# Condition rows, first chunk and transfer order at the start of a fused transformer's projection stage

### What is the reference?

```python
emb = silu(_sin_emb(timestep)) @ W_ada + b_ada          # (2, 1024)
scale, shift = split(emb[:, None, :], 2, axis=-1)
x = _ln(src) * (1.0 + scale) + shift
q = (x @ Wq + bq)...; k = (x @ Wk + bk)...; v = (x @ Wv + bv)...
scores = einsum('bhqd,bhkd->bhqk', q / sqrt(HEAD_DIM), k) + attention_bias
scores = where(src_mask, -inf, scores)
...                                                     # softmax, Wo, feed-forward, three more blocks
```

### Which lines change?

The rows of each batch are signalled by themselves: `rows_ready` is raised after batch 0's 16 matmuls and again after batch 1's. VectorE spreads the features before it takes the first chunk's statistics, then works out scale and shift of batch 0 alone, scales and shifts the first chunk tile by tile, with a signal for each tile (`p_first_ready`), on which TensorE's turns and GpSimd's addition wait. Batch 1's scale and shift are worked out behind the turns; a semaphore (`p_rows_read`) keeps the projection's third product from overwriting their PSUM before. The low parts of Wk and Wv move behind that. Of the transfers, `w_ada` goes ahead of the first chunk of x, the mask goes behind Wq's low part, Wq is issued once the time steps and frequencies have landed, and Wk and Wv behind the sigmoid; Wv is loaded into another buffer (`vt`).

```diff
@@ -206,7 +206,8 @@
         ang_ready, sin_ready, sig_ready = k.sem("ang_ready"), k.sem("sin_ready"), k.sem("sig_ready")
         spread_ready, rows_ready, bias_ready = k.sem("spread_ready"), k.sem("rows_ready"), k.sem("p_bias_ready")
         var_ready, sd_ready = k.count("p_var_ready"), k.count("p_sd_ready")
-        xm_ready, xb_ready = k.count("xm_ready"), k.count("xb_ready")
+        xm_ready, xb_ready = k.count("xm_ready", early=-1), k.count("xb_ready")
+        first_ready, rows_read = k.count("p_first_ready"), k.sem("p_rows_read")
         x0_out = k.count("p_x0_out", unit=16)
         tile_turned, hi_ready, lo_ready = k.count("p_tile_turned"), k.count("p_hi_ready"), k.count("p_lo_ready")
         qk_ready, part_hi, part_lo = k.count("qk_ready"), k.count("part_hi"), k.count("part_lo")
@@ -214,7 +215,7 @@
         v_ready, vt_ready = k.count("v_ready"), k.count("vt_ready")
         v_out = k.count("p_v_out", unit=16)
 
-        raw = [xin[:, 1].rearrange("p t n -> p (t n)"), xm[:, 1].rearrange("p t n -> p (t n)"), full[:].rearrange("p j n -> p (j n)")]
+        raw = [xin[:, 1].rearrange("p t n -> p (t n)"), xm[:, 1].rearrange("p t n -> p (t n)"), vt[:].rearrange("p t n -> p (t n)")]
         flat = [[h[:].rearrange("p c n -> p (c n)") for h in pair] for pair in w]
 
         with nc.Block() as block:
@@ -232,10 +233,10 @@
 
                 sp.dma_start(t_raw[:], d["itok_B_34_63"].partition_broadcast(P)).then_inc(emb_in, 16)
                 sp.dma_start(freqs[:], d["freqs"]).then_inc(emb_in, 16)
+                sp.dma_start(w_ada[:], d["L0_cond_W_ada"].rearrange("(c p) n -> p c n", p=P)).then_inc(ada_in, 16)
                 load_x(0)
-                sp.dma_start(w_ada[:], d["L0_cond_W_ada"].rearrange("(c p) n -> p c n", p=P)).then_inc(ada_in, 16)
+                sp.wait_ge(w_lo.sem, w_lo.at(0))
                 load_mask(0)
-                sp.wait_ge(w_lo.sem, w_lo.at(0))
                 load_x(1)
                 for n in range(n_chunks):
                     b, cols = n // NCB, slice(n % NCB * CH, (n % NCB + 1) * CH)
@@ -270,14 +271,19 @@
                 pool.dma_start(bo[:], d["L0_cond_bo"].partition_broadcast(P)).then_inc(bias_in, 16)
                 pool.wait_ge(bias_in, 64)
                 for n in range(n_chunks):
-                    pool.wait_ge(xm_ready.sem, xm_ready.at(n))
+                    if n == 0:
+                        pool.wait_ge(first_ready.sem, first_ready.at(TPC - 1))
+                    else:
+                        pool.wait_ge(xm_ready.sem, xm_ready.at(n))
                     pool.tensor_tensor(xin[:, n % 2], xm[:, n % 2], bo[:].unsqueeze(1).broadcast_to([P, TPC, dim]), ALU.add)\
                         .then_inc(xb_ready.sem, 1)
 
             @block.tensor
             def _(pe):
                 def turn(n, i):
-                    if i == 0:
+                    if n == 0:
+                        pe.wait_ge(first_ready.sem, first_ready.at(i))
+                    elif i == 0:
                         pe.wait_ge(xm_ready.sem, xm_ready.at(n))
                     if n * TPC + i >= 2:
                         pe.wait_ge(lo_ready.sem, lo_ready.at(n * TPC + i - 2))
@@ -292,7 +298,7 @@
                         for c in range(KT):
                             last = pe.matmul(pqk[:, 2 * b + part, :], spread[:, b, c, :], w_ada[:, c, part * dim:(part + 1) * dim],
                                              start=(c == 0), stop=(c == KT - 1))
-                last.then_inc(rows_ready, 1)
+                    last.then_inc(rows_ready, 1)
                 for i in range(TPC):
                     turn(0, i)
                 for n in range(n_chunks):
@@ -302,6 +308,8 @@
                         i = n * NQK + p
                         if n == 0 and p % KT == 0:
                             pe.wait_ge(w_lo.sem, w_lo.at(p // KT))
+                        if i == 2:
+                            pe.wait_ge(rows_read, 1)
                         if i >= 4:
                             pe.wait_ge(part_hi.sem, part_hi.at(i - 4))
                         wh, wl = w[p // KT]
@@ -338,19 +346,23 @@
                     act.wait_ge(tile_turned.sem, tile_turned.at(n * TPC + i))
                     act.activation(xT[n % 2][:, 0, :, i * P:(i + 1) * P], turned[:, i % 2], ACT.Copy).then_inc(hi_ready.sem, 1)
 
-                for i, name in enumerate(("L0_cond_Wq", "L0_cond_Wk", "L0_cond_Wv")):
+                def load_weight(i, name):
                     act.dma_start(raw[i].rearrange("p (c n) -> p c n", c=KT), d[name].rearrange("(c p) n -> p c n", p=P)).then_inc(w_in[i], 16)
+
+                act.wait_ge(emb_in, 32)
+                load_weight(0, "L0_cond_Wq")
                 act.wait_ge(ang_ready, 1)
                 act.activation(sc[:], ang[:], ACT.Sin).then_inc(sin_ready, 1)
                 act.wait_ge(sin_ready, 1)
                 act.activation(sg[:], sc[:], ACT.Sigmoid).then_inc(sig_ready, 1)
+                load_weight(1, "L0_cond_Wk")
+                load_weight(2, "L0_cond_Wv")
                 root(0)
                 for i in range(3):
                     high(i)
                 for i in range(TPC):
                     turned_hi(0, i)
                 act.wait_ge(bias_ready, 1)
-                act.wait_ge(w_lo.sem, w_lo.at(2))
                 for n in range(n_chunks):
                     for p in range(NQK):
                         i = n * NQK + p
@@ -446,7 +458,6 @@
                 dve.tensor_tensor(turns[:], turns[:], e[:], ALU.max)
                 dve.drain()
                 dve.tensor_scalar(ang[:, :, 2:4], turns[:], -1.0, float(np.pi / 2), ALU.mult, ALU.add).then_inc(ang_ready, 1)
-                stats(0)
                 dve.wait_ge(sig_ready, 1)
                 dve.tensor_tensor(feat[:], sc[:], sg[:], ALU.mult)
                 dve.drain()
@@ -454,23 +465,30 @@
                     for c in range(KT):
                         last = dve.tensor_scalar(spread[:, b, c, :], ones[:], feat[:, b, c:c + 1], None, ALU.mult)
                 last.then_inc(spread_ready, 1)
+                stats(0)
                 normalise(0)
                 low(0)
+
+                def condition(b):
+                    dve.wait_ge(rows_ready, b + 1)
+                    dve.scalar_tensor_tensor(out=scale1[:, b, :], in0=pqk[:, 2 * b, :], scalar=1.0, in1=b_ada[:, 0:dim],
+                                             op0=ALU.add, op1=ALU.add)
+                    return dve.tensor_tensor(shift[:, b, :], pqk[:, 2 * b + 1, :], b_ada[:, dim:], ALU.add)
+
+                dve.wait_ge(bias_in, 64)
+                dve.tensor_scalar(b_qk[:, 0, :], b_qk[:, 0, :], q_scale, None, ALU.mult).then_inc(bias_ready, 1)
+                dve.wait_ge(b_ada_in, 16)
+                condition(0)
+                dve.drain()
+                for i in range(TPC):
+                    dve.tensor_tensor(xm[:, 0, i, :], xm[:, 0, i, :], scale1[:, 0, :], ALU.mult)
+                    dve.drain()
+                    dve.tensor_tensor(xm[:, 0, i, :], xm[:, 0, i, :], shift[:, 0, :], ALU.add).then_inc(first_ready.sem, 1)
+                for i in range(TPC):
+                    turned_lo(0, i)
+                condition(1).then_inc(rows_read, 1)
                 low(1)
                 low(2)
-                dve.wait_ge(bias_in, 64)
-                dve.tensor_scalar(b_qk[:, 0, :], b_qk[:, 0, :], q_scale, None, ALU.mult).then_inc(bias_ready, 1)
-                dve.wait_ge(rows_ready, 1)
-                dve.wait_ge(b_ada_in, 16)
-                for b in range(batches):
-                    dve.tensor_tensor(scale1[:, b, :], pqk[:, 2 * b, :], b_ada[:, 0:dim], ALU.add)
-                    dve.tensor_tensor(shift[:, b, :], pqk[:, 2 * b + 1, :], b_ada[:, dim:], ALU.add)
-                dve.drain()
-                dve.tensor_scalar(scale1[:], scale1[:], 1.0, None, ALU.add)
-                scale(0)
-                move(0)
-                for i in range(TPC):
-                    turned_lo(0, i)
                 for n in range(n_chunks):
                     more = n + 1 < n_chunks
                     for p in range(NQK):
```

### What did one profiled run look like?

The page is one execution under the profiler, slowest core; times in us unless marked ns, Lnnn a source line. Parts: engine busy times, 40 slices in busy tenths (PEclk is TensorE's granted clock), DMA queues, the critical chain, the costliest instruction groups (busy, mean ns, idle before and its releaser), DMA issues. The chain is left out here.

```text
span 4186.1 us, 88822 instructions
## 1 busy us (share of the span) xinstructions
PE 4016.1 (96%) x35668; PEld 3255.8 (78%) x35732; DVE 2815.3 (67%) x3671; ACT 2380.0 (57%) x3406; POOL 2378.8 (57%) x987
## 2 busy tenths in 40 slices
PE   6996999999999999999999988999999999999967
PEld 4885888888888788887888877888888888888853
DVE  5664888888888888888888864444344344554436
ACT  3554888888888888887888843223233211311113
POOL 1114999999999899999999702222222011121106
PEclk9997999999999999999999999999999999999988
DMA  5888999999999899998998682001001200210032
GB/s 210 296 285 301 331 345 335 331 339 338 337 334 347 299 339 337 332 347 300 340 334 318 227 275 81 21 27 35 21 21 57 73 21 21 101 38 31 11 115 81
DMA packets 296529, 871.70 MB, mean 208 GB/s; under 512 B 37668, under 2 KB 120612, under 8 KB 227684
## 3 DMA queue, kind: packets, MB, share of 16 engines
q1 hardware_dynamic: 281060, 841.55, 57.0%
q10 hardware_dynamic: 14064, 24.13, 1.7%
q0 software_dynamic: 1168, 3.02, 0.2%
HBM read 759.54 MB, written 109.05 MB: 207 GB/s over the span
## 5 line engine op out<-in xcount | busy, mean ns | idle before, releaser
L640 POOL TENSOR_TENSOR scores<-scores,mask 128x2048 f32<-128x2048 f32 (+1 forms) x512 | 1961.0, 3878 | 125.2 <-DMA scores<-in_fside_Bx16xSxS 124.7
L741 DVE CUSTOM_DVE_ANT_0 scores<-ps_s,scores 128x2048 f32<-128x2048 f32 x512 | 1173.4, 2292 | 243.6 <-PE ps_s L655 145.0
L665 PE MATMUL ps_t<-ident,scores 128*128 128x128 f32 x8192 | 1094.8, 277 | 0.7 <-DVE probsT L748 0.7
L665 PEld LDWEIGHTS ps_t<-ident,scores 128*128 128x128 f32 x8192 | 921.3, 141 | 168.6 <-ACT probsT L775 62.3
L767 ACT ACTIVATE scores<-scores,neg_top 128x2048 f32<-128x2048 f32 x512 | 1027.1, 2006 | 36.4 <-DVE neg_top L741 26.9
L1272 ACT ACTIVATE act_out<-up,b 128x512 f32<-128x512 f32 x256 | 176.1, 688 | 969.2 <-PE up L127 969.0
L655 PE MATMUL ps_s<-keys,queries 96*128 96x512 f32 x2048 | 625.0, 426 | 47.9 <-DMA keys<-scratch_k 18.1
L748 DVE COPY probsT<-ps_t 128x512 f32<-128x512 f32 x1024 | 660.5, 686 | 6.6 <-PE ps_t L665 6.5
L775 ACT ACTIVATE probsT<-ps_t 128x512 f32<-128x512 f32 x1024 | 552.0, 589 | 33.7 <-PE ps_t L665 21.8
L700 PE MATMUL ps_pv<-probsT,values 128*32 128x128 f32 x16384 | 556.6, 276 | 0.9 <-DVE probsT L748 0.9
L700 PEld LDWEIGHTS ps_pv<-probsT,values 128*32 128x32 f32 x16384 | 419.1, 109 | 87.5 <-issue 87.4
(11 more groups left out here) (311 smaller groups left out, 5070.1 us busy)
## 6 DMA issues: line engine op xcount, KB each, us to landing
scores<-in_fside_Bx16xSxS SPq DMA_DIRECT2D x512, 1024.0 KB, 7.2
mask<-scratch_mask SPq DMA_DIRECT2D x128, 512.0 KB, 7.9
queries<-scratch_q SPq DMA_DIRECT2D x384, 64.0 KB, 3.2
keys<-scratch_k SPq DMA_DIRECT2D x96, 256.0 KB, 7.4
scratch_q<-parts SPq DMA_DIRECT2D x64, 256.0 KB, 4.6
scratch_k<-parts SPq DMA_DIRECT2D x64, 256.0 KB, 2.9
scratch_mask<-mask_rows SPq DMA_DIRECT2D x32, 512.0 KB, 5.0
xin<-in_x SPq DMA_DIRECT2D x8, 1024.0 KB, 7.2
```

The costliest lines, as they stand in the source:

```text
L640: pool.tensor_tensor(part, part, mask[:, it % 2, 0:pool_cols(n)], ALU.add).then_inc(masked.sem, 1)
L665: last = pe.transpose(ps_t[:, bank, i * P:(i + 1) * P], scores[:, slot, kt * P:(kt + 1) * P], ident[:])
L741: dve.tensor_tensor_reduce(out=part, in0=ps_s[:], in1=part, scale=-1.0, scalar=-LOW, op0=ALU.add, op1=ALU.min, accum_out=neg_top[:, n % HG ...
```

### What were the times without the change?

| | before |
|---|---|
| time, median of 3 runs | 4188.16 us (4187.79 to 4191.63) |
| profiled execution, own time | 4188.23 us |
| span of the profiled execution | 4186.1 us |
| mean granted TensorE clock | 0.98 |
| TensorE busy | 4016.1 us (96% of the span) |
| VectorE busy | 2815.3 us (67%) |
| ScalarE busy | 2380.0 us (57%) |
| GpSimd busy | 2378.8 us (57%) |
| DMA | 871.70 MB, 208 GB/s on average |

### Faster or slower?

| | before | after |
|---|---|---|
| time, median of 7 runs each | 4189.24 us (4187.71 to 4195.65) | 4176.45 us (4174.18 to 4180.23) |
| profiled execution, own time / span | 4188.23 / 4186.1 us | 4176.41 / 4174.5 us |
| first projection matmul starts | 57.92 us | 42.07 us |
| last store of V is issued (end of the stage) | 340.67 us | 327.50 us |

A forecast was written before the change was run, and what follows sets the result against it. The prediction took the kernel's start as one 57.92 us chain before the first projection matmul, with TensorE gapless behind it. Starting near 41 instead of 57.9 us saves 17 us, giving 4171 us, range 4165 to 4179.

The forecast's parts named there:

- w_ada lands at about 14 to 16 us, the features are spread by 18: Start of the projection: w_ada, 3 MB from 6 us at 400 GB/s, lands by 14 to 16 instead of 26.9 us.
- Batch 0's half is out by 28.2, four tiles are scaled by 35.5: First chunk: TensorE multiplies condition rows from 18.3 to 35.0 us; VectorE meanwhile scales and shifts four tiles by about 35.5.
- The turns end near 41 and the first product starts there: First chunk's turns on TensorE: 5.8 us from first transpose to first projection matmul, from near 35.2 to near 41 us.
- TensorE's idle time of 8.49 us: TensorE's wait after the condition rows, while VectorE scales and shifts the whole first chunk; claimed to go entirely.
- an earlier start should move the end one for one: Behind the first projection matmul TensorE has no gap, so 17 us earlier there moves the stage's end and everything behind.
- The way to the other side: Rival: shared queues land w_ada as late, Wk and Wv later; splits delay first stores; about 4188 us (within 0.2%: 0.07).

### Why was the prediction right, and where it missed?

The prediction was 4171 us, 17 us less than before; measured were 4176.45 us, 12.8 us less by the medians (interval 10.9 to 19.3). The direction and the mechanism held: the start of the first chunk was a chain, and a shorter chain moves everything behind it.

**The main cause.** VectorE could take batch 0's condition rows at 31.05 us instead of 43.64, because batch 0's rows were signalled without batch 1's, and because all rows started earlier: the features were spread before VectorE waited for x, and w_ada was loaded ahead of x. With the statistics put back ahead of the features, the end of the projection stage (the last V store, 340.67 us before the change, 327.50 after) came at 332.99 us; with one signal for both batches as well, at 340.97, and the time was that of the kernel before (ratio 0.9999, 0.9976 to 1.0021). With the new transfers alone it came at 340.97 too, with all but the transfers at 330.81. So the order of work alone is worth 9.9 us, and the transfers 3.3 us more, but only on top of it. Early features and an early w_ada need each other. With the old transfers the rows started at 26.86 us, as before (26.89), although the features were early; there batch 0's signal brought VectorE to them 6.9 us sooner (36.74 us). With the new transfers alone they started at 27.88. What batch 0's signal adds once both are early was not tried: in the changed kernel all rows were out at 33.08 us, only 2 us after VectorE came to them. Split along the chain, the gain is 12.6 us from the earlier rows, 3.3 us from the shorter way between rows and first product (14.28 us before, 11.02 after), less 2.7 us for the clock: 13.2 us. That adds up the same times again and is no test of its own.

**Forecast: w_ada lands at about 14 to 16 us, the features are spread by 18.** w_ada landed at 17.5, the features were out at 13.9. The forecast had only the biases beside w_ada at first, as if Wq started at 10 us, when the time steps and frequencies landed before. In every kernel with the new transfers they landed by 5.9 us, so the angles came 4.1 us earlier and so did Wq's 1 MB, beside w_ada. The two misses cancelled, by luck: the rows started at 17.5 us, where 18.3 was forecast.

**Forecast: Batch 0's half is out by 28.2, four tiles are scaled by 35.5.** The rows were out at about 26.2, the tiles scaled at 37.97. The forecast had not moved x: behind w_ada in its queue, and with the weights on ScalarE's, it landed at 22.8 us instead of 19.0, and VectorE worked from there almost without a pause until the first chunk was scaled. With Wq's load put behind the sigmoid x landed 0.8 us sooner and VectorE's chain moved by the same 0.8. The Trainium skill, "DMA: Bandwidth & Descriptors", section "Issuing engines are not separate DMA queues", says that transfers started by different engines run on the same DMA engines and interleave. The trace agrees: from 12 to 22.8 us transfers that SyncE and ScalarE issued were in flight together, at 393 GB/s on average.

**Forecast: The turns end near 41 and the first product starts there.** It started at 42.07, 15.85 us earlier than before, of 17 forecast. TensorE's idle time of 8.49 us did not go as forecast: pauses of 0.84, 0.71 and 2.77 us were left of it, and the 1.41 us ahead of the first product stayed. Turning began at 33.92 us, before the forecast 35.2, but took 8.15 us to the first product instead of 5.8, as it waited for the tiles; the two partly cancelled.

**Forecast: an earlier start should move the end one for one. This step failed.** 15.85 us at the first product became 13.17 at the stage's end. The granted clock was 0.50 from 38 to 48 us, so the first matmuls of the product followed one another at 0.43 us instead of 0.23 (14 steps took 6.07 us instead of 3.39), and the stage took 285.43 us from there instead of 282.75. Before the change the clock had also fallen, during the 8.49 us of idle time, but was back when the product began. With matmuls put into the pauses it stayed at 1.00 and the stage took 283.04 us, though the fill itself delayed the product to 45.94 us and so gained nothing on the whole. The Trainium skill, "TensorE: Matmul & The Clock Gate", section "What's actually happening", says that the throttled clock is the default and that activity releases it; the trace agrees, with 0.50 after the pauses and 1.00 once the product had run for 6 us. I had read the first product at the full clock in the trace before and had taken that over.

**Behind the stage** the shift held to within the scatter: 13.17 us at its end, 11.6 by the spans of the two traces, 12.8 by the medians. Attention, over the eight traces of this study, took 2032.8 to 2035.4 us without any pattern in what had been changed ahead of it.

**The way to the other side** was that w_ada would land as late as before and the gain be used up. It landed 9.4 us earlier; and even with the old transfers, which bring it at 26.9 us, 9.9 us of the stage's gain stayed. Nor did the later splits hold anything up: they were done at 47.6 us, and behind the first product TensorE waits for nothing up to the end of the stage.

### What carries over to other kernels?

Before a start-up chain is shortened, write down for each link what it waits for, transfers included, and move every transfer that is reordered: what is put first delays what is put behind it. Transfers issued in the order of use pay only if the instructions that use them stand in that order too. And count the clock: an engine that works earlier but in pieces may run its next stretch at the half clock, so the time from the new start is not the time from the old one.

### What did the runs show of the hardware?

- Whether the clock falls does not follow from the pauses alone. Two of the kernels had almost the same turns, with pauses of 1.07 and 1.41 us: in one trace of each, one kept 1.00 and the other was at 0.50 from 50 to 52 us.
- An f32 matmul of 512 columns is two records in the trace (13 added matmuls made 26 of them), 0.43 us apart at the full clock; counted by records, its cost is taken at half its size.
- The first records of the condition rows are 0.85 us apart, twice as far, although the windows view shows a clock of 1.00 there. In the kernel after, the step falls to 0.43 us at 20.9 us, and the trace's first record of the clock, to 1.00, is at 20.7: ahead of its first record the 1.00 of the view is no measurement.
- The first small loads depend on what is issued beside them: the frequencies took 6.5 and 6.6 us to land in the two kernels with Wq, Wk and x issued around them, and 2.3 us in the six with w_ada and x behind them and no weights yet on ScalarE's queue.
